# Graph attention on one core: a prologue with 20 chunks of x on chip, the inverse on GpSimd, output blocks in pairs

**Profiler page.** The page is one execution under the profiler, slowest core; times in us unless marked ns, Lnnn a source line. Parts: engine busy times, 40 slices in busy tenths (PEclk is TensorE's granted clock), DMA queues, the critical chain, the costliest instruction groups (busy, mean ns, idle before and its releaser), DMA issues. The chain is left out here.

```text
span 1091.0 us, 24411 instructions
## 1 busy us (share of the span) xinstructions
PE 972.8 (89%) x8963; PEld 831.9 (76%) x8963; DVE 978.4 (90%) x1579; ACT 958.3 (88%) x1606; POOL 401.7 (37%) x317
## 2 busy tenths in 40 slices
PE   4667799899999999899998999999999999888987
PEld 3445688788878888787887888787887878777776
DVE  4379999999999999999999999999999999999973
ACT  3368999999999999998999999998999989988974
POOL 2313323334343433334343343334333343333334
PEclk9769999999999999999999999999999999999999
DMA  4366665666676676666766666766766566766614
GB/s 129 113 184 168 167 174 163 193 181 193 190 207 181 180 217 180 189 179 197 200 190 197 180 195 188 208 176 186 211 191 186 172 192 171 198 179 184 180 35 150
DMA packets 325654, 195.11 MB, mean 179 GB/s; under 512 B 9760, under 2 KB 321312, under 8 KB 325536
## 3 DMA queue, kind: packets, MB, share of 16 engines
q1 hardware_dynamic: 325536, 193.56, 62.2%
HBM read 176.69 MB, written 16.84 MB: 177 GB/s over the span
## 5 line engine op out<-in xcount | busy, mean ns | idle before, releaser
L689 POOL TENSOR_TENSOR direct<-prob,inv 128x1024 f16<-128x1024 f32 x128 | 242.6, 1895 | 590.7 <-DVE inv L605 585.2
L589 DVE CUSTOM_DVE_ANT_0 prob<-tp,f_row 128x2048 f32<-128x2048 bf16 x128 | 293.3, 2291 | 4.9 <-issue 4.4
L378 PE MATMUL acc<-v,direct 128*128 128x256 f16 x1024 | 280.2, 274 | 11.1 <-DVE direct L613 6.0
L360 PE MATMUL acc_st<-v,stored 128*128 128x256 f16 x992 | 270.2, 272 | 22.2 <-DVE z_st L629 21.6
L380 PE MATMUL acc<-v,direct 128*128 128x256 f16 x1024 | 279.9, 273 | 0.0
L382 PE MATMUL acc<-v,direct 128*128 128x256 f16 x1024 | 279.9, 273 | 0.0
L362 PE MATMUL acc_st<-v,stored 128*128 128x256 f16 x992 | 270.3, 272 | 0.0
L361 PE MATMUL acc_st<-v,stored 128*128 128x256 f16 x992 | 270.3, 272 | 0.0
L439 ACT ACTIVATE prob<-prob,shift 128x2048 f32<-128x2048 f32 x128 | 256.6, 2005 | 10.8 <-issue 0.4
L432 ACT ACTIVATE prob<-prob,f 128x2048 f32<-128x2048 f32 x128 | 255.6, 1997 | 0.0
L331 PEld LDWEIGHTS tp<-ident_b,neg 128*128 128x128 bf16 x2048 | 119.5, 98 | 94.1 <-issue 92.1
(11 more groups left out here) (71 smaller groups left out, 1222.4 us busy)
## 6 DMA issues: line engine op xcount, KB each, us to landing
raw<-in_adj SPq DMA_DIRECT2D x128, 1024.0 KB, 6.0
x_in<-in_x SPq DMA_DIRECT2D x128, 128.0 KB, 5.0
y<-in_x SPq DMA_DIRECT2D x128, 128.0 KB, 4.6
out<-y SPq DMA_DIRECT2D x128, 128.0 KB, 3.7
f_row<-f_scratch SPq DMA_DIRECT2D x32, 256.0 KB, 5.0
f_scratch<-f_t SPq DMA_DIRECT2D x128, 0.5 KB
w_cat<-in_W SPq DMA_DIRECT2D x1, 256.0 KB, 2.9
prob<-in_a SPq DMA_DIRECT2D x1, 256.0 KB, 3.7
```

Source lines behind the costliest of these rows:

```text
L360: nc.tensor.matmul(bank[:, 0:FO], p_st[:, 0, rows], v_c[:, 0, :], start=(c == 0), stop=False)
L378: nc.tensor.matmul(acc[:, m, :], p_d[:, 0, rows], v_c[:, 0, :], start=(j == 0 and m % 2 == 0), stop=False, skip_group_check=True)
L589: nc.vector.tensor_tensor_reduce(out=prob[:, c % 2, :], in0=tp_b, in1=f1_row[:, b % 2, :], scale=1.0, scalar=-3.0e38, op0=ALU.add, op1=ALU ...
L689: nc.gpsimd.tensor_tensor(direct[:, c % 2, 0, :], p[:, 0:HALF], k.to_broadcast([P, HALF]), ALU.mult).then_inc(hi_direct, 1)
```

**Old kernel.**

| | before |
|---|---|
| median of 3 runs | 1094.68 us |
| the profiled execution, its own time | 1092.74 us |
| its span | 1091.0 us |
| TensorE busy | 972.8 us (89%) |
| VectorE busy | 978.4 us (90%) |
| ScalarE busy | 958.3 us (88%) |
| GpSimd busy | 401.7 us (37%) |
| first and last score pass (L589) start | 61.9 and 1049.8 us |
| granted clock of TensorE, mean | 0.984 |

**Task.**

```python
# x (8, 2048, 256) f32, adj (8, 2048, 2048) int32, W (256, 256), a (512, 1)
h  = relu((x - mean(x)) / sqrt(var(x) + 1e-5))       # over the last axis
Wh = einsum('bnf,fo->bno', h, W)
f1, f2 = Wh @ a[:256, 0], Wh @ a[256:, 0]
e  = f1[:, :, None] + f2[:, None, :]
e  = where(e >= 0, e, 0.2 * e)
attention = softmax(where(adj > 0, e, -9e15), axis=1)  # over i, for each j
out = x + elu(einsum('bij,bjo->bio', attention, Wh))
```

**Change tried.** The first 20 chunks of x come in early, into the half of `stored` that is not used yet; the early `xn` and `h_t` lie there too. Statistics run further ahead. In the prologue, TensorE transposes and ScalarE's ReLU of chunk c + 1 stand ahead of Wh of chunk c. The f1 of chunks 12 to 15 goes over TensorE and ScalarE instead of DRAM. W is scaled once, so the splits of v need no scale. The inverse of the total is made by GpSimd. Output blocks are finished in pairs (x load, elu, add, store of 256 rows). VectorE's `add_halves` stands ahead of the statistics.

```diff
-    RX = 7;  RY = 8;  RZ = 3;  RE = 4
+    EARLY = 20;  RX = 6;  RY = 4;  RZ = 4;  RE = 2
...
-        h_t = sb("h_t", [P, 2, KC, P], F32)
+        h_t = sb("h_t", [P, KC, P], F32)
...
+        spare = stored[:, 1].rearrange("p g h c -> p (g h c)").bitcast(F32).rearrange("p (i c) -> p i c", c=F)
+        x_early, xn_early, h_t_early = spare[:, 0:EARLY], spare[:, EARLY:EARLY + 4], spare[:, EARLY + 4:EARLY + 6]
...
+        def measured_at(s):
+            c = s + 26 if s + 26 < EARLY else s + 23
+            return c if c >= EARLY or s + 26 < EARLY else None
+        def sent(piece):
+            return piece != 3
...
-        ORDER = {2: [0, 8], 3: [1], 4: [2], 5: [3, 9], 6: [4], 7: [5], 8: [6], 9: [7],
-                 10: [10], 11: [11], 12: [12], 13: [13], 14: [14], 15: [15]}
-        ORDER_LAST = {2 + q: [q, 8 + q] for q in range(8)}
+        ORDER = {2: [4], 3: [0], 5: [1], 7: [2], 9: [3], 11: [5], 13: [6], 15: [7]}
+        ORDER_LAST = {2: [4], 3: [0], 4: [5], 5: [1], 6: [6], 7: [2], 8: [7], 9: [3]}
...
 # sync: 4 single loads of x, W, a, then 4 chunks a load, raw 0 and 1
+            for g in range(1, EARLY // 4):
+                r = 4 * g % C * P
+                sp.dma_start(x_early[:, 4 * g:4 * g + 4, :],
+                             x[4 * g // C, r:r + 4 * P, :].rearrange("(c p) f -> p c f", p=P)
+                             ).then_inc(x_early_in[3 + g], 16)
+            load_raw(0)
+            load_raw(1)
...
 # tensor
+            def spread_last_f1():
+                pe.wait_ge(f_ready, C)
+                pe.wait_ge(v_ready, 14)
+                for m in range(4):
+                    f1 = f12[:, f1_col(12 + m):f1_col(12 + m) + 1]
+                    last = nc.tensor.matmul(acc_banks[:, 1, m * P:(m + 1) * P], f1.to_broadcast([P, P]), ident[:],
+                                            start=True, stop=True)
+                last.then_inc(f1_spread, 1)
...
-            for s in range(FIRST, END + 2):
+            turn_max_w()
+            for s in range(-18, 0):
+                transpose_x(s + LEAD + 1)
+                if s == -18:
+                    spread_max_w()
+                if s == -1:
+                    spread_last_f1()
+                if chunk(s + LEAD):
+                    make_wh(s + LEAD)
+            transpose_mask(0)
+            for s in range(END + 2):
...
 # scalar
-                nc.scalar.activation(v[:, c % RV, 0, :], wh_bank(c)[:, 0:FO], ACT.Copy, scale=k_in).then_inc(v_hi, 1)
+                nc.scalar.copy(v[:, c % RV, 0, :], wh_bank(c)[:, 0:FO]).then_inc(v_hi, 1)
...
-            for s in range(FIRST, END + 2):
+            for s in range(-18, 0):
+                make_h(s + LEAD + 1)
+                if s == -1:
+                    keep_last_f1()
+                if chunk(s + LEAD):
+                    take_f(s + LEAD)
+                    split_v_high(s + LEAD)
+            for s in range(END + 2):
...
 # vector
+                nc.vector.tensor_scalar(w_nat, w_nat, tops[:, 5:6], None, ALU.mult).then_inc(w_scaled, 1)
...
-                nc.vector.scalar_tensor_tensor(out=v[:, c % RV, 1, :], in0=wh_bank(c)[:, 0:FO], scalar=k_in,
-                                               in1=v[:, c % RV, 0, :], op0=ALU.mult, op1=ALU.subtract
-                                               ).then_inc(v_ready, 1)
-                nc.vector.reciprocal(inv_total[:, c % R:c % R + 1], total[:, c % R:c % R + 1]).then_inc(recip_s, 1)
-                nc.vector.tensor_scalar(inv[:, c % R:c % R + 1], inv_total[:, c % R:c % R + 1], 2.0 ** P_BITS, None,
-                                        ALU.mult).then_inc(inv_ready, 1)
+                nc.vector.tensor_tensor(v[:, c % RV, 1, :], wh_bank(c)[:, 0:FO], v[:, c % RV, 0, :], ALU.subtract
+                                        ).then_inc(v_ready, 1)
...
 # gpsimd, split_high
+                pool.wait_ge(prob_ready, c + 1)
+                nc.gpsimd.tensor_scalar(t, total[:, c % R:c % R + 1], 2.0 ** -P_BITS, None, ALU.mult).then_inc(total_s, 1)
+                pool.wait_ge(total_s, c + 1)
+                wait(pool, lo_stored, c - R + 1)
+                nc.gpsimd.tensor_tensor(k, t, minus_one[:], ALU.pow).then_inc(inv_ready, 1)
                 pool.wait_ge(inv_ready, c + 1)
```

More of the change, by code:

```diff
@@ L38, in graph_attention @@
     LEAD = 17
+    EARLY = 20
     RV = 34
     RF = 20
-    RX = 7
+    RX = 6
     RS = 8
-    RY = 8
-    RZ = 3
-    RE = 4
+    RY = 4
+    RZ = 4
+    RE = 2
     R = 4
@@ L69, in graph_attention @@
         z_st = sb("z_st", [P, RZ, FO], F32)
-        elu = sb("elu", [P, RE, FO], F32)
+        elu = sb("elu", [P, RE, 2 * FO], F32)
         x_in = sb("x_in", [P, RX, F], F32)
-        y = sb("y", [P, RY, FO], F32)
+        y = sb("y", [P, RY, 2, FO], F32)
         xn = sb("xn", [P, 2, F], F32)
-        h_t = sb("h_t", [P, 2, KC, P], F32)
+        h_t = sb("h_t", [P, KC, P], F32)
         f12 = sb("f12", [P, 64 + RF], F32)
@@ L92, in graph_attention @@
         minus_half = sb("minus_half", [P, 4], F32)
+        minus_one = sb("minus_one", [P, 1], F32)
         top = sb("top", [P, R], F32)
@@ L108, in graph_attention @@
         x_in_s = [sem(f"x_in_s{i}") for i in range(RX)]
+        x_early_in = [sem(f"x_early_in{i}") for i in range(4 + EARLY // 4 - 1)]
         x_res_in = [sem(f"x_res_in{i}") for i in range(RY)]
@@ L123, in graph_attention @@
         w_max_all = sem("w_max_all")
-        k_ready = sem("k_ready")
+        w_scaled = sem("w_scaled")
         w_times_a = sem("w_times_a")
@@ L127, in graph_attention @@
         f1_turned = sem("f1_turned")
+        f1_spread = sem("f1_spread")
+        f1_last = sem("f1_last")
         neg_ready = sem("neg_ready")
@@ L134, in graph_attention @@
         prob_ready = sem("prob_ready")
-        recip_s = sem("recip_s")
+        total_s = sem("total_s")
         inv_ready = sem("inv_ready")
@@ L161, in graph_attention @@
         f_ready = sem("f_ready")
-        k_in = tops[:, 5:6]
         k_out = tops[:, 4:5]
@@ L172, in f2_col, with x_buf, xn_buf, h_buf @@
             return 64 + c % RF
-        FIRST = -24
+        def x_buf(c):
+            return x_early[:, c, :] if c < EARLY else x_in[:, (c - EARLY) % RX, :]
+        def xn_buf(c):
+            return xn_early[:, c % 4, :] if c < LEAD + 2 else xn[:, c % 2, :]
+        def h_buf(c):
+            return h_t_early[:, c % 2, :].rearrange("p (k c) -> p k c", k=KC) if c < LEAD else h_t[:]
+        def measured_at(s):
[3 more added lines that the diff above has]
+            return piece != 3
+        def pieces_sent(n):
+            return n - (1 if n > 3 else 0)
+        FIRST = -26
         END = LAST + 13
@@ L226, in finish, with rows_of @@
             return finish_at.get(s, [])
-        def output_rows(k):
+        def rows_of(tensor, k):
             b, i = finishing[k]
-            r = (NB + i if i < NB else i - NB) * P
-            return b, slice(r, r + P)
+            r = (NB + 2 * i if i < 4 else 2 * (i - 4)) * P
+            return tensor[b, r:r + 2 * P, :].rearrange("(t p) f -> p t f", p=P)
         def h_prime(k):
             b, i = finishing[k]
-            return z_st[:, i % RZ, :] if i < NB else z_direct[:, i - NB, :]
+            z = z_st[:, 2 * i % RZ:2 * i % RZ + 2, :] if i < 4 else z_direct[:, 2 * (i - 4):2 * (i - 4) + 2, :]
+            return z.rearrange("p t o -> p (t o)")
         finish_index = {item: k for k, item in enumerate(finishing)}
@@ L243, in load_x @@
             def load_x(c):
-                wait(sp, xn_ready, c - RX + 1)
-                sp.dma_start(x_in[:, c % RX, :], x[c // C, c % C * P:(c % C + 1) * P, :]
-                             ).then_inc(x_in_s[c % RX], 16)
+                if c - RX >= EARLY:
+                    sp.wait_ge(xn_ready, c - RX + 1)
+                sp.dma_start(x_buf(c), x[c // C, c % C * P:(c % C + 1) * P, :]).then_inc(x_in_s[(c - EARLY) % RX], 16)
             def load_raw(c):
@@ L253, in write_f1 @@
             def write_f1(piece):
-                sp.wait_ge(f1_turned, piece + 1)
+                sp.wait_ge(f1_turned, pieces_sent(piece + 1))
                 b, q = divmod(piece, 4)
@@ L261, in read_f1 @@
                 b, q = divmod(piece, 4)
-                sp.wait_ge(f1_written, 64 * (piece + 1))
+                sp.wait_ge(f1_written, 64 * pieces_sent(piece + 1))
                 wait(sp, scores, C * (b - 1))
@@ L272, in _ @@
                          a.rearrange("o one -> one o").to_broadcast([P, 2 * FO])).then_inc(a_in, 16)
-            for c in range(4, RX):
+            for g in range(1, EARLY // 4):
[5 more added lines that the diff above has]
+            load_raw(1)
+            for c in range(EARLY, EARLY + RX):
                 load_x(c)
             for s in range(FIRST, END + 2):
[L276 to L279, removed]
                 if chunk(s + 3) and s + 3 >= 2:
                     load_raw(s + 3)
-                if chunk(s + 25) and s + 25 >= RX:
-                    load_x(s + 25)
```

(92 more changed lines are left out.)

26 lines of the change are left out of this document (8 added, 18 removed).

**Estimate beforehand.** TensorE, VectorE and ScalarE were taken to share the steady limit, each working about 7.3 to 7.4 us of a 7.78 us step. 1094.7 - 16 (prologue) - 20 (steady) - 1 (tail) = 1058 us; predicted 1060, range 1040 to 1090.

**Outcome.** The kernel now needs 4.8% less time.

The kernel takes 1041.14 us (median, 1040.86 to 1042.74) against 1094.48 us: a ratio of 0.9516, 95% interval 0.9492 to 0.9540, 53.3 us less.

A forecast was written before the change was run, and what follows sets the result against it.

The forecast's parts named there:

- the steady part: Steps between score passes: VectorE loses 0.35 us a step, ScalarE waits 0.2; step 7.78 to about 7.62 us, 20 us saved.
- The prologue: Before the first score pass: 2.0 us a chunk instead of 2.8 over 17 chunks, plus about 3 us; 16 us less.
- the wait for f1: End of the prologue: sending the last f1 piece through TensorE saves about 3 us of this wait.
- ScalarE's new wait for the inverse: Steady part: ScalarE gets the inverse from GpSimd and waits 0.2 us a step on average.
- The strongest way to be slower: Steady part: power takes 1.99 us per exponential, ScalarE waits 0.8, step 8.1, kernel about 1115 us; slower by over 0.3%: 0.13.
- Pairs: Steady part: elu in pairs saves a few hundredths of a us a step on VectorE.
- The tail: End of the kernel: gains 1 us at most.

**Why the prediction was right in its direction and short in its size.**

The kernel went from 1094.5 to 1041.1 us; the forecast was 1060 us, range 1040 to 1090, so the time lies inside at the very edge. 53.3 us were gained and some 35 forecast, and it is the width of the range, not its account of the steady part, that takes the result in. The step that failed is the steady part of the sum.

**The main cause of the measured outcome** is the steady step, 7.779 to 7.496 us, which is 35.9 of the 51.8 us by which the span fell. It is made by three parts of the change together. VectorE's add of the two halves of a stored block moved from behind its split of v (Wh in two f16 parts; ScalarE makes the high and VectorE the low one) to the front of its step, and the aggregate of the statistics moved ahead of that split with it: alone in the kernel before this order gave 15.6 us, and taken back in the changed kernel it cost 19.8 us. The inverse moved from VectorE to GpSimd: alone 7.4 us, taken back 16.3 us. W scaled once, so that both splits of v lose their scale: taken back, 8.8 us. Order and inverse together gave 28.2 us in the kernel before, more than 15.6 + 7.4 = 23.0: each leaves a limit that the other takes away. In the changed kernel the three taken back one by one add up to 44.9 us, more than 35.9, so there is no one share for each.

**The steady part: 0.35 us a step less for VectorE, by the inverse, and so 7.62 us a step and 20 us in all.** It was 35.9 us, and a step fell to 7.496 us. This step failed twice. First, all but a few hundredths of the gain was put on the inverse. Alone it gave 7.4 us: it took 0.28 us a step of VectorE's work away (busy 91.7% of a steady stretch for 95.2%), but VectorE then waited 90.8 us for ScalarE's split of v, where it had waited 52.7 us: the engine with the highest share was not the one that set the pace. Second, the order was not priced, though the change moves it and the trace before has a wait that points at it:

```profile
PE acc_st L360 <- DVE z_st L629: 21.6, 47, 0.7
```

TensorE waited 21.6 us in 47 waits for the add of the halves (z_st). That add needs nothing of the split of v that stood ahead of it. Its wait closed a ring over three engines: Wh, ScalarE's split, VectorE's split, the add, TensorE's next block, the next Wh. With the add in front the ring is open, and the wait is gone. The place of the gain bears this out: of the 14.2 us that the new order alone took off between the first and last score passes, 11.1 us lie in the 48 steps of the middle that have an add, 2.7 us in the 48 that have none, 0.4 us in the first 16 steps, which have no add yet, and none in the last 15, which have adds but no split of v. The inverse alone gained 4.6, 4.8 and 2.2 us in the first 16, the 48 without an add and the last 15, and nothing in the 48 with one. An order with the add moved and the aggregate left was not run.

**W scaled once was not counted at all.** ScalarE's split of v went from 0.48 to 0.38 us and VectorE's from 0.48 to 0.42 us. With the scale put back on both, the changed kernel took 1049.94 us, 8.8 us more, 0.07 us a step.

**The prologue: 0.8 us less in each of 17 chunks and 3 us of the wait for f1, 16 us.** Measured 17.2 us, but by other terms, so the near match is luck. The 2.8 us a chunk from which it started was 48 us over 17 and had the wait for f1 in it, which the 3 us then took off again. The low splits of v came 1.55 us apart, not 2.0 (before 2.61, from 13.98 to 55.80 us), which gives 17.0 us. The way from the last of them to the first score pass went from 6.10 to 1.47 us, 4.6 us. Against these, the first split is 4.4 us later: GpSimd takes its instructions in order, and the power for chunks 4 to 7, which waits for statistics that VectorE makes behind the scaling of W, stands ahead of normalising chunk 1; TensorE waited 5.26 us for that, to 15.51 us, with the first Wh behind it; W itself was scaled by 11.4 us. TensorE's granted clock had a mean of 0.78 of 2.4 GHz between 28 and 55 us before, so it stood at 1.2 GHz for part of that time; TensorE had been busy 12.3 of the 18 us ahead of that. After, it stayed at 1.00 up to 44 us and had a mean of 0.79 from 44 to 60 us, with TensorE busy 19.4 of the 23 us ahead of that. What that clock is worth of the 17.2 us was not tried apart.

**ScalarE's new wait for the inverse: estimated 0.2 us a step.** Measured 21.2 us over 128 steps, 0.17 us. The size was right.

**The strongest way to be slower: a power of 1.99 us after every exponential.** It did not come. The power of one column took 0.58 us on average and the small product ahead of it 0.37 us; the inverse was there about 1.0 us after the exponential. The 1.99 us belonged to the power of four columns at one place of the step: in the steady part it is 1.98 to 2.00 us in the kernel before, 1.01 to 1.02 us in the changed one, and 1.99 us again with VectorE's old order put back.

**Pairs: "saves a few hundredths" a step.** They saved nothing and seem to cost. With single blocks in the changed kernel the time was 1037.44 us, 3.7 us less (ratios to before 0.9482, 0.9467 to 0.9498, and 0.9516, 0.9492 to 0.9540; the two were not run beside each other and the intervals overlap a little, but the steps in their traces point the same way, 7.471 and 7.496 us). ScalarE's wait for the inverse is 7.4 us with single blocks and 21.2 us with pairs, and the first low split on VectorE 1.36 and 1.48 us.

**The tail: "gains 1 us at most".** It got 1.3 us longer, 42.5 for 41.2 us. In every kernel with the inverse on GpSimd it was 42.2 to 42.5 us, in every one with the inverse on VectorE, whatever else was changed, 41.1 to 41.3 us; so it is the inverse's longer way that shows there.

**What to carry to other kernels.**

Where several engines are all near 95%, look for the ring of waits before pricing work: an instruction that stands in its engine's order behind one that it doesn't need, while another engine waits for it, is worth moving first; here most of its wait came back as time (21.6 us of waits, 15.6 us of time by the new order alone). Taking work from the fullest engine pays little while such a ring is closed (7.4 us alone) and more once it is open (12.6 us on top of the new order). A finer, even spread of small work over the steps can be as good as fewer and larger instructions or better: here, with single blocks, ScalarE waited 7.4 us for GpSimd's inverse and with pairs 21.2 us.

**What the runs showed of the hardware.**

**An add on GpSimd holds up an instruction of VectorE that reads two operands from SBUF.** VectorE's first low split of the probabilities takes 1.24 to 1.29 us in most steps of the changed kernel; where GpSimd's add of 512 elements (a pair of output blocks) is still under way when it begins, it takes longer, 1.3 to 2.3 us. One such step, all engines:

```profile
504.08 1.27 POOL L768 TENSOR_TENSOR y<-y,elu 128x512 f32<-128x512 f32 x1
...
504.42 2.01 DVE L668 SCALAR_TENSOR_TENSOR direct<-prob,inv,direct 128x1024 f16<-128x1024 f32 x1
```

That is 0.73 us more than the 1.28 us of an undisturbed one, while the add had 0.93 us to go. The Trainium skill (SBUF — State Buffer, "SBUF: two separate sides") says that VectorE with two SBUF inputs and GpSimd share a port pair under an exclusive lock, and that whichever starts first blocks the other. By that rule the split waits for the rest of the add; the trace agrees within 0.2 us, and not in this step alone: in the 49 steps of the changed kernel in which such an add had 0.2 to 1.2 us to go, the split was longer by that time less 0.19 to 0.21 us (0.12 us for 0.32 to go, 0.35 for 0.55, 0.74 for 0.93, 1.00 for 1.20).

**A VectorE instruction seems to hold up GpSimd too.** In the kernel before, the power of four columns on GpSimd starts at 564.98 us, 0.17 us into this low split, and takes 1.99 us:

```profile
564.81 1.28 DVE L613 SCALAR_TENSOR_TENSOR direct<-prob,inv,direct 128x1024 f16<-128x1024 f32 x1
```

In the changed kernel the split of v stands between, the power starts first, and takes 1.01 us:

```profile
526.74 1.01 POOL L756 TENSOR_TENSOR rstd<-var_eps,minus_half 128x4 f32<-128x4 f32 x1 [0.34 <-DVE var_eps L631]
526.87 0.42 DVE L660 TENSOR_TENSOR v<-pre,v 128x256 f16<-128x256 f32 x1 [0.21 <-ACT v L472]
...
527.21 1.28 DVE L668 SCALAR_TENSOR_TENSOR direct<-prob,inv,direct 128x1024 f16<-128x1024 f32 x1
```

Here the low split begins 0.54 us before the power ends and isn't longer for it (1.28 us). So the power doesn't block VectorE to its end, as the add nearly does. By the same section of the Trainium skill, the lock is held for the whole instruction; for this power the trace differs, as the low split would have had to wait 0.54 us.
